# Plain attentions: DVE's shift ahead of addition and norm, query copies in pairs, a key part placed by DMA

## The chip, the cores and the metric

The kernel runs on one core of one Trainium2 chip. The metric is device time in microseconds (us). The engines are PE (matmuls), DVE (VectorE), ACT (ScalarE), POOL (GpSimd) and SP, which issues all DMAs. Each has its own queue of instructions and works through it in order; between engines there are only semaphores, written by hand here.

## The reference, cut to what matters

Four layers work on x (8 blocks of 128 tokens, width 128): cross-attention on a context of the same size, then a feed-forward part, each on a layer-normed input and added back.

```
x = x + L0_attention(norm(x), ctx)      # no projections
x = x + L0_ffn(norm(x))                 # ternary weights, quantised inputs
x = x + L1_attention(norm(x), ctx)      # q, k, v, out projected, with biases
x = x + L1_ffn(norm(x))                 # 8 experts, top 2, with a capacity
x = x + L2_attention(norm(x), ctx)      # each query keeps its 32 best keys
x = x + L2_ffn(norm(x))                 # experts choose tokens
x = x + L3_attention(norm(x), ctx)      # as L1, with a temperature per head
x = x + L3_ffn(norm(x))                 # 8 experts, all computed, top 2 kept

attention: scores = q k^T / sqrt(8), softmax over 128 keys, times v; 16 heads of width 8
```

"Plain attentions" are those of layers 0, 1 and 3.

## The kernel before, in words

Everything lives in SBUF; x stays in `x_res`. The stages follow each other: attn0, bit0, attn1, moe1 interleaved with attn2, the choice of tokens (ecr2, ec2), attn3, moe3. A plain attention runs over the 8 blocks b, and inside a block over four head groups g of four heads. It is software-pipelined: `step(b)` of each engine's `attention` does the heads of block b, prepares the queries of block b + 2 (LAG is 2) and finishes block b - 2 (or b - 1). Steps run from 0 to 9.

For one head group: PE multiplies queries by keys into S_BANK (L870, 512 columns, four heads side by side, since `k_st` holds the keys masked per head in its index j = 0 to 3). DVE takes the row maximum (L2075) and subtracts it into `p_sb` (L2083, the "shift"). ACT takes the exp (L1569). PE turns the weights (L975), ACT copies them out (L1575), PE multiplies them by the values (L986). After four groups ACT copies the result (L1581), PE turns it back into W_BANK, which is bank 2 (L1006), DVE divides (reciprocal L2105, product L2111, giving `on`), PE turns and projects (L1014, L1018) and DVE adds to x (L1945; in attn0, which has no projection, L1942).

For the queries of block b + 2: DVE normalises (`scaled`, L1917, giving `xn`), PE turns `xn` into A_BANK (L836), ACT copies it (L1517), PE makes the queries of four groups in A_BANK (L843), ACT copies them to `qb` with the bias (L1528, four instructions; L1525, one, in attn0), POOL splits `qb` into a high and a low half in `q_st` (L605, L608), and PE may score. `turn_input` waits for `qb` of the block before, as the copies read the bank that it writes. Statistics for the block after (L2097, L2108, L2116) and POOL's `pow` (L582) lie between. In a step POOL first waits for `xn` of b + 2, then splits b + 1.

The order of the instructions on an engine is that of the code in its `step`; nothing reorders it. A wait holds up all that stands behind it on its engine.

Attention 3's keys come from DRAM (`key_parts`) unmasked into `k_part` and are placed into `k_st` by multiplication with `head_mask`: j = 0 by DVE (`place_first`), j = 1 by ACT between the experts' work, j = 2 and 3 by ACT in `place_rest`, for blocks 0 to 3 ahead of the attention and for blocks 4 to 7 inside its steps 0 and 1. The reason for masking anew is that `places`, the storage of `k_st`, holds `selT` (j = 0), `picks` (j = 2) and the token parts `x_parts` and `x_rest` (j = 3) during the choice of tokens. Keys of attentions 1 and 2 are placed by DMAs of 8 rows each, which leave the other rows zero.

## Time and profile before

| | |
|---|---|
| median of 3 runs | 754.17 us (752.36 to 755.68) |
| the profiled execution | 753.33 us, of which the span of instructions is 751.5 us |
| PE busy | 597.1 us (79%) |
| DVE busy | 578.8 us (77%) |
| ACT busy | 507.4 us (68%) |
| POOL busy | 297.5 us (40%) |
| attn0, about | 24 to 95 us |
| attn1, about | 139 to 205 us |
| choice of tokens, about | 476 to 564 us |
| attn3, about | 564 to 626 us |

The span is what lies between the first and the last instruction; what is left of the execution's time lies around it. Busy shares are means over stages with very different limits, so they tell little about a change inside one stage; the views below are of single stretches.

### The profile page before, as it was taken

Reading aid. Unit: us, or ns where it says so; the run is one execution under the profiler, and the core shown is the slowest. Engines: PE = TensorE matmul, PEld = TensorE weight load, DVE = VectorE, ACT = ScalarE, POOL = GpSimd, SP = SyncE. Lnnn points to the kernel's source line nnn. Section 1 sums busy time; section 2 is a strip of 40 time slices with the busy share of each in tenths; the row PEclk is TensorE's granted clock in tenths of the full one; section 3 lists DMA queues with packets and bytes.
Section 4 is the critical chain, followed back from the end, with each engine's and each line's share of the span. In section 5 each row is a group of like instructions: output and inputs, shape, how many; then the busy total and the mean of one; then the engine's idle time right before and its main releaser. Section 6 shows DMA issues by size and latency. Waiting matters only on the chain. (4 is left out here: it accounts for less than half of the span.)

```text
span 751.5 us, 16018 instructions
## 1 busy us (share of the span) xinstructions
PE 597.1 (79%) x5147; PEld 488.6 (65%) x5150; DVE 578.8 (77%) x2623; ACT 507.4 (68%) x1104; POOL 297.5 (40%) x383
## 2 busy tenths in 40 slices
PE   6589868799898777777777653545987999999998
PEld 5466523566697666666666532334985668999998
DVE  8989899788627999999999999767458884333332
ACT  7478745689546787887878732210868887877785
POOL 7744101544035676777767674220015530000000
PEclk9789989899999999999999955555999999999999
DMA  4232375732300000000000110000060000000000
GB/s 141 33 47 15 59 230 98 213 60 40 57 1 2 1 1 2 1 2 2 1 1 2 44 59 12 0 0 1 2 225 1 1 3 1 5 5 8 6 5 8
DMA packets 37154, 26.20 MB, mean 35 GB/s; under 512 B 11286, under 2 KB 30798, under 8 KB 37071
## 3 DMA queue, kind: packets, MB, share of 16 engines
q1 hardware_dynamic: 37071, 25.18, 14.1%
q8 instruction: 42, 0.69, 0.4%
q14 instruction: 41, 0.34, 0.1%
HBM read 19.92 MB, written 3.67 MB: 31 GB/s over the span
## 5 line engine op out<-in xcount | busy, mean ns | idle before, releaser
L2217 DVE MATCH_REPLACE8 sb_shared<-sb_v,sb_shared 128x128 f32<-128x128 f32 x512 | 135.1, 273 | 0.0
L582 POOL TENSOR_TENSOR sb_rstd<-sb_ve,sb_minus_half 128x1 f32<-128x1 f32 x48 | 27.2, 567 | 217.0 <-DVE sb_ve L1912 204.1
L2211 DVE MAX8 sb_v<-sb_shared 128x8 f32<-128x128 f32 x512 | 110.0, 276 | 0.2 <-ACT sb_shared L1662 0.2
L1137 PE MATMUL bank<-sb_w,sb_hT 128*128 128x128 f32 x512 | 71.3, 283 | 34.9 <-ACT sb_id_rep L1671 33.4
L1137 PEld LDWEIGHTS bank<-sb_w,sb_hT 128*128 128x128 f32 x512 | 64.3, 196 | 39.4 <-ACT sb_hT L1640 38.9
L1768 ACT ACTIVATE sb_k_part<-bank,sb_b_col 128x128 f32<-128x128 f32 x256 | 70.5, 388 | 25.2 <-PE bank L937 25.1
L2331 DVE SCALAR_TENSOR_TENSOR sb_x_res<-bank,sb_gates,sb_x_res 128x128 f32<-128x128 f32 x64 | 22.4, 351 | 68.8 <-PE bank L1298 68.6
L1575 ACT COPY sb_pt_sb<-bank 128x512 f32<-128x512 f32 x96 | 57.1, 595 | 25.2 <-PE bank L975 24.3
L2083 DVE TENSOR_TENSOR sb_p_sb<-bank,sb_mx 128x512 f32<-128x512 f32 x96 | 66.8, 696 | 5.8 <-DVE sb_mx L2075 0.5
L904 PE MATMUL bank<-sb_ctx_tok,sb_w 128*128 128x128 f32 x512 | 69.6, 280 | 0.0
L2075 DVE TENSOR_REDUCE sb_mx<-bank 128x4 f32<-128x512 f32 x96 | 65.4, 681 | 5.4 <-PE bank L870 5.1
L937 PE MATMUL bank<-sb_xnT,sb_w 128*128 128x128 f32 x512 | 68.8, 278 | 0.0
L1569 ACT ACTIVATE sb_p_sb<-sb_p_sb 128x512 f32<-128x512 f32 x96 | 61.8, 644 | 9.8 <-DVE sb_p_sb L2083 9.6
L1298 PE MATMUL bank<-sb_w,sb_k_part 128*128 128x128 f32 x512 | 67.2, 275 | 0.2 <-ACT sb_k_part L1768 0.2
L904 PEld LDWEIGHTS bank<-sb_ctx_tok,sb_w 128*128 128x128 f32 x512 | 63.2, 194 | 2.5 <-issue 2.4
L937 PEld LDWEIGHTS bank<-sb_xnT,sb_w 128*128 128x128 f32 x512 | 62.2, 192 | 1.0
L1298 PEld LDWEIGHTS bank<-sb_w,sb_k_part 128*128 128x128 f32 x512 | 62.1, 192 | 0.4 <-ACT sb_k_part L1768 0.4
L975 PE MATMUL bank<-sb_ident,sb_p_sb 128*128 128x128 f32 x384 | 59.5, 279 | 0.0
L870 PE MATMUL bank<-sb_k_st,sb_q_st 128*128 128x512 f32 x96 | 49.3, 513 | 8.5 <-DVE sb_p_sb L2083 3.6
L640 POOL TENSOR_TENSOR sb_x_res<-sb_x_res,sb_id_rep 128x128 f32<-128x128 f32 x64 | 29.3, 458 | 64.6 <-ACT sb_id_rep L1671 64.3
L975 PEld LDWEIGHTS bank<-sb_ident,sb_p_sb 128*128 128x128 f32 x384 | 48.5, 143 | 8.0 <-issue 2.1
L649 POOL TENSOR_SCALAR sb_shared<-sb_shared 128x512 f32<-128x512 f32 x31 | 46.4, 1497 | 0.0
(337 smaller groups left out, 1393.1 us busy)
## 6 DMA issues: line engine op xcount, KB each, us to landing
sb_w<-in_L_ffn_w SPq DMA_DIRECT2D x16, 256.0 KB, 5.5
sb_k_st<-key_parts SPq DMA_DIRECT2D x64, 64.0 KB
sb_w<-in_L_ffn_W SPq DMA_DIRECT2D x16, 256.0 KB, 4.5
key_parts<-sb_k_part SPq DMA_DIRECT2D x6, 512.0 KB, 7.4
sb_k_part<-key_parts SPq DMA_DIRECT2D x4, 512.0 KB, 8.2
sb_k_st<-sb_k_part SPq DMA_DIRECT2D x48, 32.0 KB
sb_w<-in_L_ffn_W_down SPq DMA_DIRECT2D x2, 456.0 KB
sb_w<-in_L_ffn_W_up SPq DMA_DIRECT2D x1, 682.0 KB
```

Source lines behind the costliest of these rows:

```text
L904: ins = pe.matmul(inner_bank(b, e)[:, P * c:P * (c + 1)], w1[:, e, P * c:P * (c + 1)], m_xnT[:, b, :], start=True, stop=True)
L937: ins = pe.matmul(S_BANK[e % 4][:, P * c:P * (c + 1)], w1[:, e, P * c:P * (c + 1)], xnT[:, p, :], start=True, stop=True)
L975: ins = pe.transpose(PT_BANK[g % 2][:, P * j:P * (j + 1)], p_sb[:, g, j, :], ident[:, :])
L1137: ins = pe.matmul(Y_BANK[1][:, 0:D], hT[:, e % 2, c, :], w2[:, e, c, :], start=(c == 0), stop=(c == NC - 1))
L1298: ins = pe.matmul(Y_BANK[e3 % 2][:, 0:D], hT3[:, e3 % 4, c, :], w2[:, e3, c, :], start=(c == 0), stop=(c == NC - 1))
L1569: act.activation(flat, flat, ACT.Exp, scale=C).then_inc(s["p"], 1)
L1575: act.copy(pt_sb[:, g % 2, :, :].rearrange("p j k -> p (j k)"), PT_BANK[g % 2][:, :]).then_inc(s["pt"], 1)
L1768: ins = act.activation(hT3[:, e % 4, c, :], S_BANK[e % 4][:, P * c:P * (c + 1)], ACT.Gelu, bias=b1_col[:, e, c:c + 1])
L2075: return own.mark(dve.tensor_reduce(mx[:, g, :], scores, AX, ALU.max))
L2083: dve.tensor_tensor(p_sb[:, g, :, :], scores, mx[:, g, :].unsqueeze(2).to_broadcast([P, GH, P]), ALU.subtract).then_inc(s["sx"], 1)
L2211: found[j] = own.mark(dve.max(v8[:, r, j, rnd, :], src[:, r, j, :]))
L2217: ins = dve.match_replace(sel[:, r, j, :], v8[:, r, j, rnd, :], src[:, r, j, :], TAKEN)
```

## The change

DVE: in a step's g = 0 the shift comes directly behind the maximum, then the reciprocal, then `scaled`; in g = 3 the shift comes ahead of the addition. PE: from block 2 on the input is turned into W_BANK, without a wait for `qb` (block 2 keeps it) but, from block 4 on, with one for `on` of four blocks before; the wait for `qb` moves to the query products. ACT: the four query copies become two in g = 3 and two in the next step's g = 0, ahead of the input copy. Keys: j = 3 of attention 3 is placed by four DMAs from `key_parts` behind attention 2's last scores; ACT places j = 2 for all eight blocks ahead of the attention, nothing inside it. `x_parts` and `x_rest` move beside `wu2`, in the storage of `w2`. PE waits for attn0's `xnT` of block 3 ahead of the turned ternary weights, as these use W_BANK too.

```diff
+        beside = early[:, NEG * F2:NC * E * D]
+        x_rest = beside[:, 0:B * XP]
+        x_parts = beside[:, B * XP:B * XP + 3 * B * XP // 2].bitcast(BF16).rearrange("p (i n) -> p i n", i=3)
...
+            sp.wait_ge(s["s_ps"], of("attn2", "s_ps", B - 1, NG))
+            for part in range(NPART):
+                lo = GW * part + DK * (GH - 1)
+                source = key_parts[2, part % 2, :, :].rearrange("(g j d) t -> j d g t", g=NG, j=GH)
+                sp.dma_start(k_st[lo:lo + DK, GH - 1, :, :, :].rearrange("p g b k -> p g (b k)").bitcast(F32),
+                             source[GH - 1]).then_inc(k3_placed, 16)
+
             sp.wait_ge(up_ps, NEG)
...
             def turn_input(ph, b, p):
                 pe.wait_ge(s["xn"], of(ph, "xn", b))
-                if ph == "attn1" and b == LAG:
-
-                    pe.wait_ge(kc_low, UNITS)
-
-                pe.wait_ge(s["qb"], of(ph, "qb", b, 0))
-                pe.transpose(A_BANK[:, 0:P], xn[:, p, :], ident[:, :]).then_inc(s["xnT_ps"], 1)
+                if b <= LAG:
+                    pe.wait_ge(s["qb"], of(ph, "qb", b, 0))
+                if b >= 2 * LAG:
+                    pe.wait_ge(s["on"], of(ph, "on", b - 2 * LAG))
+                to = W_BANK if b >= LAG else A_BANK
+                pe.transpose(to[:, 0:P], xn[:, p, :], ident[:, :]).then_inc(s["xnT_ps"], 1)
...
                 pe.wait_ge(s["xnT"], of(ph, "xnT", b))
+                if b >= LAG and 0 in groups:
+
+                    pe.wait_ge(s["qb"], of(ph, "qb", b, 0))
+                    if ph == "attn1" and b == LAG:
+                        pe.wait_ge(kc_low, UNITS)
...
                     if ph == "attn3":
+                        pe.wait_ge(k3_placed, 16 * NPART)
...
                 def turn_ternary():
                     pe.wait_ge(wb_ready, 3)
+                    pe.wait_ge(s["xnT"], of("attn0", "xnT", LAG + 1))
...
-                if j1 == GH:
+                if j1 == GH - 1:
                     ins.then_inc(k_masked, 1)
...
-                place_keys(b, 2, GH)
+                place_keys(b, 2, GH - 1)
...
                         if g == 1 and has(2):
-                            copy_input(ph, b + 2, p)
+                            copy_input(ph, b + 2, p, W_BANK[:, 0:P])
...
                         if g == 3 and has(2):
-                            copy_queries(ph, b + 2, p)
+                            copy_queries(ph, b + 2, p, groups=range(2))
+                        if g == 0 and b >= 1 and has(1) and layer is not None:
+                            copy_queries(ph, b + 1, 1 - p, groups=range(2, NG))
...
-                        if g in (1, 3) and ph == "attn3" and isinstance(b, int) and b < 2:
-                            place_rest(HB + 2 * b + g // 2)
...
-                for b in range(HB):
+                for b in range(B):
                     place_rest(b)
...
                         if has(0):
                             n = maximum(b, g)
-                        if g == 0 and has(2):
-                            scaled(ph, b + 2, p).then_inc(s["xn"], 1)
                         if g == 1 and has(3):
                             if before:
                                 hold(dve, s["x"], of(before, "x", b + 3))
                             m = own.mark(dve.bn_stats(stats[:, q, :], xb_of(b + 3)))
+                        if has(0):
+                            shift(b, g, n)
                         if g == 3 and has(-2) and layer is not None:
                             add(ph, b - 2, p, R_BANK)
-                        if has(0):
-                            shift(b, g, n)
                         if g == 0 and has(-2):
                             dve.wait_ge(s["oq_ps"], of(ph, "oq_ps", b - 2))
                             o = W_BANK[:, :].rearrange("p (h v) -> p h v", h=NH)
                             r = own.mark(dve.reciprocal(rden[:, p, :], o[:, :, DK]))
+                        if g == 0 and has(2):
+                            scaled(ph, b + 2, p).then_inc(s["xn"], 1)
```

## Rows read from the trace of the kernel before

**Rows 1.** Windows, attn1 and attn0: us, busy PE, PEld, DVE, ACT, POOL, clock, DMA.
```profile
164.00:171.00 7.00, 6.70 (x70) 4.92 (x69) 6.28 (x16) 6.24 (x17) 3.73 (x6) 1.00 0.46 72
58.40:64.90 6.50, 6.49 (x66) 4.56 (x65) 6.22 (x16) 5.55 (x12) 3.25 (x5) 1.00 0.09 9
```

**Rows 2.** Chain of waits, attention 3: start, us, work.
```profile
593.99 0.28 ACT sb_pt_sb L1575
...
595.00 1.14 ACT sb_qb L1528 x4
```

**Rows 3.** Timeline, attn1, a full turn: start, us, engine, line, operation [idle before].
```profile
161.82 1.04 POOL L605 TENSOR_TENSOR sb_q_st<-sb_qb,sb_one 128x512 fp32r<-128x512 f32 x1 [0.55 <-ACT sb_qb L1528]
...
163.31 0.61 PE L843 MATMUL bank<-sb_xnT,sb_wq_rep 128*128 128x128 f32 x4
...
165.57 0.48 PE L870 MATMUL bank<-sb_k_st,sb_q_st 128*128 128x512 f32 x1
...
167.56 0.60 PE L975 MATMUL bank<-sb_ident,sb_p_sb 128*128 128x128 f32 x4
...
168.53 0.61 ACT L1575 COPY sb_pt_sb<-bank 128x512 f32<-128x512 f32 x1
...
168.81 0.30 PE L836 MATMUL bank<-sb_ident,sb_xn 128*128 128x128 f32 x1 [0.30 <-ACT sb_qb L1528]
...
169.00 0.67 ACT L1569 ACTIVATE sb_p_sb<-sb_p_sb 128x512 f32<-128x512 f32 x1
...
169.53 0.30 ACT L1517 COPY sb_xnT<-bank 128x128 f32<-128x128 f32 x1
```

**Rows 4.** Timeline, attn3: query products that start out of a stall.
```profile
575.60 0.71 PE L843 MATMUL bank<-sb_xnT,sb_wq_rep 128*128 128x128 f32 x4 [0.26 <-ACT sb_xnT L1517]
```

**Rows 5.** Timeline, attn0, start of step 1: DVE and PE.
```profile
37.02 0.68 DVE L2075 TENSOR_REDUCE sb_mx<-bank 128x4 f32<-128x512 f32 x1
...
37.87 0.68 DVE L2083 TENSOR_TENSOR sb_p_sb<-bank,sb_mx 128x512 f32<-128x512 f32 x1
...
38.01 0.47 PE L836 MATMUL bank<-sb_ident,sb_xn 128*128 128x128 f32 x1 [3.29 <-DVE sb_xn L1917]
```

**Rows 6.** Timeline, DVE, attn1, end of step 5 and start of step 6.
```profile
179.70 0.29 DVE L1945 TENSOR_TENSOR sb_x_res<-bank,sb_x_res 128x128 f32<-128x128 f32 x1 [0.71 <-PE bank L1018]
...
180.51 0.68 DVE L2075 TENSOR_REDUCE sb_mx<-bank 128x4 f32<-128x512 f32 x1
181.29 0.69 DVE L2083 TENSOR_TENSOR sb_p_sb<-bank,sb_mx 128x512 f32<-128x512 f32 x1
```

**Rows 7.** Timeline, DVE and POOL beside each other, attn0 and start of attn1.
```profile
61.46 0.29 DVE L1942 TENSOR_TENSOR sb_x_res<-sb_x_res,sb_on 128x128 f32<-128x128 f32 x1
61.49 1.16 POOL L605 TENSOR_TENSOR sb_q_st<-sb_qb,sb_one 128x512 fp32r<-128x512 f32 x1 [2.21 <-issue]
...
68.01 1.04 POOL L605 TENSOR_TENSOR sb_q_st<-sb_qb,sb_one 128x512 fp32r<-128x512 f32 x1 [2.21 <-issue]
...
68.03 1.17 DVE L1942 TENSOR_TENSOR sb_x_res<-sb_x_res,sb_on 128x128 f32<-128x128 f32 x1
...
140.24 0.60 DVE L1917 TENSOR_SCALAR sb_xn<-sb_x_res,sb_mv,sb_rstd 128x128 f32<-128x128 f32 x1
...
140.84 1.27 POOL L608 TENSOR_TENSOR sb_q_st<-sb_qb,sb_q_st 64x512 fp32r<-64x512 f32 x1
```

**Rows 8.** Timeline, ACT's query copies: blocks 2 and 4 of attn1, then of attn3.
```profile
147.01 1.14 ACT L1528 ACTIVATE sb_qb<-bank,sb_bq_rep 128x128 f32<-128x128 f32 x4
...
160.61 1.14 ACT L1528 ACTIVATE sb_qb<-bank,sb_bq_rep 128x128 f32<-128x128 f32 x4
...
572.02 1.14 ACT L1528 ACTIVATE sb_qb<-bank,sb_bq_rep 128x128 f32<-128x128 f32 x4
...
588.07 1.14 ACT L1528 ACTIVATE sb_qb<-bank,sb_bq_rep 128x128 f32<-128x128 f32 x4
```

**Rows 9.** Timeline, SP's queue: loads that the new DMAs stand ahead of.
```profile
547.41 5.09 SPq L534 DMA_DIRECT2D sb_w<-in_L_ffn_W  x8
```

More of the change, by code:

```diff
@@ L221, in build @@
         picks = places[:, 2, :].bitcast(BF16).rearrange("p (e b t) -> p e b t", e=E, b=B)
-        x_parts = places[:, 3, 0:2 * B * P].bitcast(BF16)[:, 0:3 * B * XP].rearrange("p (i n) -> p i n", i=3)
-        x_rest = places[:, 3, 2 * B * P:2 * B * P + B * XP]
         y_first = pt_sb[:, :, :, :].rearrange("p a j k -> p (a j k)").bitcast(BF16)\
@@ L354, in build @@
         back_ps = sem("back_ps")
-        k3_first = sem("k3_first")
+        k3_first, k3_placed = sem("k3_first"), sem("k3_placed")
         dve_own, act_own, pool_own = sem("dve_own"), sem("act_own"), sem("pool_own")
@@ L1517, in copy_input, with copy_queries @@
                 act.copy(xnT[:, p, :], at).then_inc(s["xnT"], 1)
-            def copy_queries(ph, b, p, at=A_BANK):
+            def copy_queries(ph, b, p, at=A_BANK, groups=range(NG)):
                 layer = LAYER.get(ph)
@@ L1526, in copy_queries @@
                 else:
-                    for g in range(NG):
+                    for g in groups:
                         ins = act.activation(qb[:, P * g:P * (g + 1)], at[:, P * g:P * (g + 1)], ACT.Identity,
                                              bias=bq_rep[:, layer, g:g + 1])
-                    ins.then_inc(s["qb"], 1)
+                    if NG - 1 in groups:
+                        ins.then_inc(s["qb"], 1)
             def begin_attention(ph):
```

## The prediction

> **What bounds the kernel now.** I took the span apart by stages first and then looked only at the stages that the change touches: attention 0, attention 1 and attention 3, some 60 us each. The windows of one turn of their loop come first: in a stretch of 7.00 us of attention 1 PE is busy 6.70, DVE 6.28 and ACT 6.24 [rows 1]. No engine has room, so a turn is set either by PE alone or by a loop of waits that runs through several engines. The chain of waits says which: in each turn of attention 3 it leaves PE for ACT's copy of turned weights, goes through an exp to the four query copies (1.14 us), and back to PE's turn of the next input (L836) [rows 2]. The timeline shows the price: L836 stands 0.30 idle for `qb` because it writes into the bank that the copies read [rows 3]. A turn lasts 595.00 - 588.07 = 6.93 us [rows 2, 8]. Removing all of that idle time would leave PE's own 6.93 - 0.30 = 6.6.
>
> Attention 0 is different: DVE is busy 6.22 of 6.50 us [rows 1] and its query copy is a single one, so its input turn doesn't wait for `qb`. In attention 3 ACT also places keys during the first two turns: its query copies come at 572.02 and 588.07, 16.05 us for two turns, where attention 1, which does the same without them, takes 147.01 to 160.61, 13.60 us [rows 8].
>
> **The change part by part.** The sum is made against the profiled execution, 753.33 us (span 751.5). The median of the three timed runs is 754.17, so 0.84 above it; that much belongs to the measurement.
>
> *Key placing off ACT (gain 2.5).* Eight activations leave the first turns of attention 3; the price is read from the stage: 16.05 - 13.60 = 2.45 us [rows 8]. Ahead of the attention ACT still does eight placings (one for each of eight blocks instead of two for each of four), so nothing is gained or lost there. Four DMAs take their place, issued behind attention 2's last scores and ahead of the loads of L534; those start at 547.41 [rows 9], and the DMAs don't wait for them, so they are hidden by the whole token choice. The token parts move to free columns beside `wu2` at the same sizes: nothing. Bounds 1.5 to 2.7.
>
> *The turn without the wait for `qb` (gain 0.8).* L836 writes into W_BANK now and goes ahead. What is late next? The second pair of query copies stands on ACT behind the exp of g = 0 and ahead of the copy of the turned input (L1517), and PE's query products (L843) wait for that. The new loop: PE from L843 (163.31) to the end of the turned weights of g = 0 (167.56 + 0.60 = 168.16) is 4.85 us; L843 starting out of a stall lasts 0.71 instead of 0.61, so 4.95 [rows 3, 4]. Then ACT: weights copied 0.47 (168.53 to 169.00), exp 0.53 (169.00 to 169.53), two query copies about 0.5 (half of four), input copied 0.30, and two hand-overs of 0.05 [rows 2, 3]. Sum 6.85. So a turn falls by 0.08 and not by 0.3: five turns in each of two attentions give 0.8. If the copies cost their full 0.57 the turn is 6.92 and the gain nothing; if they lie beside other work altogether, the turn is PE's 6.6 and the gain 10 x 0.33 = 3.3.
>
> *Shift ahead of the addition (gain 0.8).* In the last turn with new queries DVE stands 0.71 idle for the output product before the addition, and the shift of g = 3 stands behind it [rows 6]. The shift can now run in that gap. In the full turns this gains nothing, as PE sets them; in the turns behind them (no new input, DVE without idle) the lead is kept. But the addition also covered the distance that a shift needs behind its maximum (180.51 to 181.29 = 0.78 with nothing between [rows 6], 0.1 more than the maximum itself, where instructions otherwise start some 0.1 before the end of the last one), so each such turn pays 0.2 back. I take 0.4 for each of attentions 1 and 3; bounds 0 and 0.7 each.
>
> *Normalised input behind the shift, start of attention 0 (loss 0.8).* Turn 1 is set by PE: L836 waits for DVE's `xn` until 38.01, after 3.29 idle, and behind it in PE's queue stand the scores, the turned weights, the ternary weights and all of the turn [rows 5]. DVE's maximum starts at 37.02 and the shift at 37.87. In the new order the shift comes at 37.02 + 0.78 = 37.80, `xn` at about 38.4 and ends near 38.75: PE starts 0.75 later. Turn 0 hides it. Bounds 0.5 and 1.0.
>
> *The same edit in attention 0's full turns (loss 0.25).* DVE is the bound there. Maximum to shift was 0.85 with `xn` between [rows 5], now 0.78 and `xn` is paid by itself, partly between reciprocal and product, which needed a distance too: about +0.08 in three turns. PE's turn of the input has slack for `xn` here.
>
> *Who holds DVE up (loss 1.5).* Instructions of DVE that read and write SBUF stop while POOL works: the addition of attention 0 that starts at 68.03, 0.02 behind POOL's first half of the split (68.01), lasts 1.17 us; the one at 61.46, 0.03 ahead of POOL's 61.49, lasts 0.29 [rows 7]. DVE's turn grows by 0.08 and POOL starts from ACT's copy, so this second addition falls behind POOL's start and pays 0.88; one turn earlier it is even. I take 0.7, bounds 0 and 1.8. In attention 1's turn 0 `xn` took 0.60 and ended as POOL's first half did (140.84); 0.77 later it meets the second half, 140.84 to 142.11 [rows 7], and ends there: up to 1.4 late, of which ACT's exp, now earlier, gives some back. I take 0.8, bounds 0 and 1.4. The Trainium skill, page "SBUF — State Buffer", section "Who interferes with whom", says that a DVE instruction with two SBUF inputs contends with a GpSimd instruction that reads SBUF, and that whichever starts first holds the shared port for the whole instruction. The trace agrees (1.17 against 0.29), and the rule speaks against this change, which moves DVE's instructions into POOL's. Without it, by durations alone, this part would be 0 and the sum 1.5 us lower.
>
> *Added waits.* PE waits for `on` of four blocks before ahead of L836: DVE's product comes soon behind the shift of g = 0, before PE gets there. The split on POOL starts only when the second pair is copied, and the scores of the next block wait for it. That loop: PE from the scores (165.57) to 168.16 is 2.59, ACT 0.47 + 0.53 + 0.57, POOL 1.04 + 1.27, hand-overs 0.3: 6.8 us [rows 3, 7]. It lies just under 6.85 and costs nothing, but nothing is left over. The wait for `xnT` ahead of the ternary weights is met in time.
>
> Sum: -2.5 - 0.8 - 0.8 + 0.75 + 0.25 + 0.7 + 0.8 = -1.6 us. 753.33 - 1.6 = **751.7 us**.
>
> **The rivals.** *A. PE alone sets the turn.* If ACT gets the second pair in without holding the input copy, a turn is 6.6 us: 2.5 us more gain, 749.2. For it: PE is busiest of all [rows 1]. Against it: ACT's fixed order, in which the pair stands ahead of the input copy.
>
> *B. The port, slower.* One mechanism, VectorE held by POOL, in attention 0: each of the four full turns pays 0.88 for its addition, instead of the 0.7 in all that I took (+2.8), and attention 1's start pays its 1.4 (+0.6): 751.7 + 3.4 = 755.1. It decides once two more turns than I took are held. This is also where the rule of the Trainium skill's page above leads, if every addition starts behind POOL. Against it: POOL waits for ACT's query copy, and a held turn moves that back too.
>
> *C. The split is late.* If POOL's split takes 0.3 longer than its rows, the second loop is 7.1 us instead of 6.85: ten turns give back 2.5, 754.2.
>
> *D. The key placing does not do what it says:* were attention 3's slow start due to something else than those activations, its 2.45 us stay, 754.2.
>
> **How the numbers follow.** My forecast 751.7 has 0.55, A 0.2, B 0.12, C 0.08, D 0.05. The measurement can tell about 0.5% (3.8 us) from no change. Only A, and the forecast with all its good ends, come near that: faster 0.2. B with the attentions' gains at zero would be slower by that much: 0.05. The rest, 0.75, is no difference. The ends of all terms give about 746.7 and 756.3; they don't meet at once, so the range for 8 in 10 is 748.5 to 755.0, which takes in A, C and D and most of the 0.84 between this execution and the median.
>
> **What would show it.** Attention 3's first three query copies as far apart as attention 1's (2.45 less). The idle time ahead of L836 gone, and a new one ahead of L843, released by L1517; a turn of 6.85. The shift of g = 3 ahead of the addition and no 0.71 idle. L836 in turn 1 of attention 0 near 38.8. One more addition of attention 0 near 1.2 us. I am wrong if the turn is 6.6 (A), if three or more additions are long (B), if the scores of g = 0 wait for POOL (C), or if PE waits for `k3_placed`.

## The result, and the profile after

| | before | after |
|---|---|---|
| median of 20 runs each | 754.62 us (752.36 to 755.99) | 749.77 us (748.72 to 754.84) |
| profiled execution | 753.33 us, span 751.5 | 750.00 us, span 748.3 |

The ratio after to before is 0.9942, 95% interval 0.9932 to 0.9953: the kernel is 0.58% faster, 4.4 us of 754.6. That lies inside the range of the prediction (748.5 to 755.0, centre 751.7), but just beyond the 0.5% up to which I had called it no difference (chance 0.75, against 0.2 for faster). (The two medians alone are 4.85 apart, the means 4.4.) The sum forecast 1.6 us; the two profiled executions differ by 3.3, since that of the kernel before was 1.3 below its median and that of the changed kernel 0.2 above.

Line numbers of the changed kernel are a little higher: L836 is L844 now, L843 L856, L870 L884, L975 L989, L1006 L1021, L1014 L1029, L1581 L1597, L1528 L1543, L1517 L1532, L1917 L1933, L1942 L1958, L605 and L608 are L613 and L616, L2075 and L2083 are L2091 and L2099.

A "turn" below is one pass of the loop over blocks. Windows of the changed kernel, a turn of attention 0 and one of attention 1, with the columns of [rows 1]:

```profile
58.40:64.90 6.50, 6.49 (x69) 4.55 (x65) 6.15 (x16) 5.55 (x12) 3.23 (x5) 1.00 0.07 5
163.98:170.81 6.83, 6.83 (x69) 4.92 (x68) 6.35 (x16) 6.19 (x16) 3.60 (x6) 1.00 0.40 64
```

The turn of attention 1 is 6.83, and the profile counts no idle time of PE in it. That is too kind to PE: its ends are modelled. The timeline of that turn shows what it waits for:

```profile
163.16 0.62 ACT L1543 ACTIVATE sb_qb<-bank,sb_bq_rep 128x128 f32<-128x128 f32 x2
163.66 0.27 ACT L1532 COPY sb_xnT<-bank 128x128 f32<-128x128 f32 x1
163.68 0.33 PE L1029 MATMUL bank<-sb_ident,sb_on 128*128 128x128 f32 x1
163.98 0.71 PE L856 MATMUL bank<-sb_xnT,sb_wq_rep 128*128 128x128 f32 x4
164.45 0.48 PE L884 MATMUL bank<-sb_k_st,sb_q_st 128*128 128x512 f32 x1
164.97 1.28 POOL L616 TENSOR_TENSOR sb_q_st<-sb_qb,sb_q_st 64x512 fp32r<-64x512 f32 x1
166.34 0.47 PE L884 MATMUL bank<-sb_k_st,sb_q_st 128*128 128x512 f32 x1
```

The copy of the turned input ends at 163.66 + 0.27 = 163.93, and PE's query products start 0.05 behind it. Between L1029 and L856 lie 0.30, where the kernel before had 0.16 (163.31 - 163.15):

```profile
163.15 0.33 PE L1014 MATMUL bank<-sb_ident,sb_on 128*128 128x128 f32 x1
```

And the first products take 0.71, not 0.61, as behind a stall [rows 3, 4]. So the loop through `xnT` sets the turn, and by these two differences about 0.25 of PE's time in it is waiting (an estimate). The second loop closes as tightly: POOL's split ends at 166.25, the scores that need it start at 166.34.

In attention 3 the query copies of blocks 2 and 4 (first pairs) come 13.50 us apart, against 16.05 in [rows 8]:

```profile
571.68 0.62 ACT L1543 ACTIVATE sb_qb<-bank,sb_bq_rep 128x128 f32<-128x128 f32 x2
...
585.18 0.62 ACT L1543 ACTIVATE sb_qb<-bank,sb_bq_rep 128x128 f32<-128x128 f32 x2
```

The start of attention 0's step 1, where [rows 5] had L836 at 38.01:

```profile
37.61 0.68 DVE L2091 TENSOR_REDUCE sb_mx<-bank 128x4 f32<-128x512 f32 x1
38.39 0.69 DVE L2099 TENSOR_TENSOR sb_p_sb<-bank,sb_mx 128x512 f32<-128x512 f32 x1
39.00 0.34 DVE L1933 TENSOR_SCALAR sb_xn<-sb_x_res,sb_mv,sb_rstd 128x128 f32<-128x128 f32 x1
39.39 0.48 PE L844 MATMUL bank<-sb_ident,sb_xn 128*128 128x128 f32 x1 [3.13 <-DVE sb_xn L1933]
```

0.78 from maximum to shift, 0.61 from shift to the normalised input: as forecast. The other 0.6 is the stage's own start, which was late in this execution: ACT's query copy ahead of it comes at 34.54 instead of 33.94.

Then two things that I had forecast otherwise. VectorE and POOL in attention 0, the turn in which [rows 7] had an addition of 1.17:

```profile
69.71 0.29 DVE L1958 TENSOR_TENSOR sb_x_res<-sb_x_res,sb_on 128x128 f32<-128x128 f32 x1
69.72 1.18 POOL L613 TENSOR_TENSOR sb_q_st<-sb_qb,sb_one 128x512 fp32r<-128x512 f32 x1 [2.21 <-DVE sb_xn L1933]
```

The addition is ahead by 0.01 and takes 0.29; POOL's instruction is the longer one. No addition of attention 0 is held any more. And the start of attention 1:

```profile
140.06 1.27 POOL L616 TENSOR_TENSOR sb_q_st<-sb_qb,sb_q_st 64x512 fp32r<-64x512 f32 x1
140.26 1.15 DVE L1933 TENSOR_SCALAR sb_xn<-sb_x_res,sb_mv,sb_rstd 128x128 f32<-128x128 f32 x1
...
141.47 0.47 PE L844 MATMUL bank<-sb_ident,sb_xn 128*128 128x128 f32 x1 [2.37 <-DVE sb_xn L1933]
```

Here the normalised input starts 0.20 behind POOL's second half and ends 0.08 behind its end (141.41 and 141.33). From block 1's to block 2's query copy it takes 147.98 - 137.35 = 10.63 us, where the kernel before took 147.01 - 138.14 = 8.87.

### The profile page after: what moved, and what is told of

Its sections match the earlier page's. It is cut to its first block and busy times, and to the rows that moved or that the text cites. A ratio compares the mean times of both kernels' runs of the same rounds, so it can differ in the third digit from the quotient of the medians.

```text
span 748.3 us, 16045 instructions
## 1 busy us (share of the span) xinstructions
PE 601.6 (80%) x5150; PEld 491.8 (66%) x5150; DVE 577.7 (77%) x2623; ACT 503.2 (67%) x1096; POOL 296.5 (40%) x383
## 5 line engine op out<-in xcount | busy, mean ns | idle before, releaser
L2099 DVE TENSOR_TENSOR sb_p_sb<-bank,sb_mx 128x512 f32<-128x512 f32 x96 | 66.2, 690 | 8.8 <-DVE sb_mx L2091 0.5
L2091 DVE TENSOR_REDUCE sb_mx<-bank 128x4 f32<-128x512 f32 x96 | 65.3, 680 | 6.6 <-PE bank L884 6.0
L989 PE MATMUL bank<-sb_ident,sb_p_sb 128*128 128x128 f32 x384 | 60.9, 283 | 0.0
L989 PEld LDWEIGHTS bank<-sb_ident,sb_p_sb 128*128 128x128 f32 x384 | 49.5, 146 | 8.3 <-issue 2.7
L884 PE MATMUL bank<-sb_k_st,sb_q_st 128*128 128x512 f32 x96 | 49.5, 518 | 5.7 <-POOL sb_q_st L616 3.4
```

The costliest lines, as they stand in the source:

```text
L884: pe.matmul(S_BANK[g % 2][:, :], q_st[:, p, P * g:P * (g + 1)], k_st[:, :, g, bass.ds(b, 1), :].rearrange("p j b k -> p j (b k)"), start=T ...
L989: ins = pe.transpose(PT_BANK[g % 2][:, P * j:P * (j + 1)], p_sb[:, g, j, :], ident[:, :])
L2091: return own.mark(dve.tensor_reduce(mx[:, g, :], scores, AX, ALU.max))
L2099: dve.tensor_tensor(p_sb[:, g, :, :], scores, mx[:, g, :].unsqueeze(2).to_broadcast([P, GH, P]), ALU.subtract).then_inc(s["sx"], 1)
```

## The experiments

Times of single stages are read from the profiles by two marks: ACT's copies of the output products (`oT`, eight in an attention) and its query copies (`qb`). "Attention 0's eight copies" is the distance from the first `oT` copy to the last.

**keys_only.** The kernel before with the key placing alone.

```diff
-                        if g in (1, 3) and ph == "attn3" and isinstance(b, int) and b < 2:
-                            place_rest(HB + 2 * b + g // 2)
+            sp.wait_ge(s["s_ps"], of("attn2", "s_ps", B - 1, NG))
+            for part in range(NPART):
...
+                sp.dma_start(k_st[lo:lo + DK, GH - 1, :, :, :].rearrange("p g b k -> p g (b k)").bitcast(F32),
+                             source[GH - 1]).then_inc(k3_placed, 16)
```

> The kernel before with the key placing alone changed (fourth head part by DMA, token parts beside wu2, no placing in attention 3's turns). My theory: attention 3's query copies of blocks 2 and 4 come 13.6 us apart instead of 16.05, all the rest as before: 2.5 us less than before (ratio 0.9967). Rival 'the placings are not what held the turns up': 16.05 stays, ratio 1.000. Rival 'the four DMAs are late': PE waits for k3_placed ahead of attention 3's first scores, and some of the 2.5 comes back there.

Measured 0.9962 (0.9948 to 0.9976), median 750.71. ACT's query copies of blocks 2, 3 and 4 in attention 3:

```profile
572.33 1.13 ACT L1537 ACTIVATE sb_qb<-bank,sb_bq_rep 128x128 f32<-128x128 f32 x4
578.96 1.13 ACT L1537 ACTIVATE sb_qb<-bank,sb_bq_rep 128x128 f32<-128x128 f32 x4
585.89 1.14 ACT L1537 ACTIVATE sb_qb<-bank,sb_bq_rep 128x128 f32<-128x128 f32 x4
```

13.56 us: the placings held the two turns up, and taking them away is over half of the whole gain. They also held the turn ahead of these two up a little: blocks 1 and 2 are 5.65 apart here, 5.84 in the kernel before. In the changed kernel the four DMAs are issued at 460.20, 87 us ahead of the next load.

**turn_only.** The kernel before with the turn alone: input into `W_BANK`, query copies in pairs, waits moved.

```diff
-                pe.wait_ge(s["qb"], of(ph, "qb", b, 0))
-                pe.transpose(A_BANK[:, 0:P], ...)
...
+                if b >= 2 * LAG:
+                    pe.wait_ge(s["on"], of(ph, "on", b - 2 * LAG))
+                to = W_BANK if b >= LAG else A_BANK
+                pe.transpose(to[:, 0:P], ...)
...
-                            copy_queries(ph, b + 2, p)
+                            copy_queries(ph, b + 2, p, groups=range(2))
+                        if g == 0 and b >= 1 and has(1) and layer is not None:
+                            copy_queries(ph, b + 1, 1 - p, groups=range(2, NG))
```

> The kernel before with the turn alone changed (input transposed into W_BANK, query copies in two pairs, waits moved). My theory, the loop PE to ACT to xnT to PE: a turn of 6.83 instead of 6.93 in attentions 1 and 3, ten turns, 1.0 us less than before (ratio 0.9987). Rival 'PE alone sets the turn': 6.6, 3.3 us less (0.9956). Rival 'the split on POOL, which starts 0.7 later after the second pair, becomes the bound': 7.0 or more, ratio over 1.000. The two slow turns of attention 3 (16.05 for two) stay.

Measured 1.0009 (0.9992 to 1.0026), median 754.22: nothing. The turn is 6.94 (`oT` copies at 160.88, 167.82, 174.77), and neither of my rivals had foreseen why. A turn of attention 1 in this kernel (its L2120 is the product that gives `on`, L1024 the output product, L1954 the addition, L2092 the shift):

```profile
170.57 0.29 DVE L2120 TENSOR_TENSOR sb_on<-bank,sb_rden 128x128 f32<-128x128 f32 x1
171.01 0.30 PE L836 MATMUL bank<-sb_ident,sb_xn 128*128 128x128 f32 x1 [0.32 <-DVE sb_on L2120]
...
174.46 0.49 PE L1024 MATMUL bank<-sb_wkvo_T,sb_onT 128*128 128x128 f32 x2
174.98 0.29 DVE L1954 TENSOR_TENSOR sb_x_res<-bank,sb_x_res 128x128 f32<-128x128 f32 x1 [0.60 <-PE bank L1024]
175.19 0.68 DVE L2092 TENSOR_TENSOR sb_p_sb<-bank,sb_mx 128x512 f32<-128x512 f32 x1
```

PE's input turn waits 0.32 for `on`, the wait that the change adds. VectorE is late with `on` because its shift of g = 3 stands behind the addition, and the addition waits 0.60 for PE's output product. That closes a loop: PE from L836 to L1024 3.45, to the addition 0.52, VectorE from there to `on` 2.54 (177.52 - 174.98, one turn later), to L836 0.44: 6.95.

**order_only.** The kernel before with VectorE's order alone.

```diff
                         if has(0):
                             n = maximum(b, g)
-                        if g == 0 and has(2):
-                            scaled(ph, b + 2, p).then_inc(s["xn"], 1)
...
+                        if has(0):
+                            shift(b, g, n)
                         if g == 3 and has(-2) and layer is not None:
                             add(ph, b - 2, p, R_BANK)
-                        if has(0):
-                            shift(b, g, n)
...
                             r = own.mark(dve.reciprocal(...))
+                        if g == 0 and has(2):
+                            scaled(ph, b + 2, p).then_inc(s["xn"], 1)
```

> The kernel before with VectorE's order alone changed (shift ahead of addition, statistics' product, and normalised input behind the reciprocal). My theory by the changed kernel's trace: the input turn of attention 0's turn 1 comes 1.4 later, most of it is won back by the end of attention 0 because no addition falls behind POOL's start (+0.3 there), attention 1's turn 0 loses 0.8 more (normalised input 1.15 long under POOL's second half instead of 0.60), the tails of attentions 1 and 3 gain 0.4 each: 0 to 1 us slower than before (ratio 1.000 to 1.0015). Rival 'order pays': the held additions that vanish and the tails are worth more than the late inputs, ratio 0.998 or less. With keys_only and turn_only it says whether the three parts add up to the 4.4 to 4.9 us of the whole change.

Measured 0.9986 (0.9973 to 0.9999), median 753.20: the other way than expected. Attention 0 starts as in the kernel before (first `oT` copy at 46.19 against 46.04), so the 1.72 by which the changed kernel's profile was late there was its own start, not the order: keys_only and turn_only, with the old order, have 47.81 and 47.74. Behind the start attention 0's eight copies take 44.42 us instead of 45.86. Two lines show the reason:

```profile
68.16 0.29 DVE L1942 TENSOR_TENSOR sb_x_res<-sb_x_res,sb_on 128x128 f32<-128x128 f32 x1
68.16 1.19 POOL L605 TENSOR_TENSOR sb_q_st<-sb_qb,sb_one 128x512 fp32r<-128x512 f32 x1 [2.20 <-DVE sb_xn L1917]
```

A tie, and VectorE has it; in the kernel before POOL led by 0.02 [rows 7], this addition took 1.17 and the next one 0.86. 0.88 + 0.57 = 1.45 is what the eight copies gain. But most of it is lost again at once, since VectorE now waits longer for the last small load ahead of attention 1's value copies:

```profile
88.03 0.43 SPq L434 DMA_DIRECT2D sb_bo_row<-in_L_xattn_bo  x1
...
92.37 1.68 DVE L1925 TENSOR_TENSOR sb_v_aug<-bank,sb_bv_row 128x128 f32<-128x128 f32 x8 [2.44 <-DMA sb_bo_row<-in_L_xattn_bo]
```

The kernel before stood 1.51 there:

```profile
92.73 1.67 DVE L1925 TENSOR_TENSOR sb_v_aug<-bank,sb_bv_row 128x128 f32<-128x128 f32 x8 [1.51 <-DMA sb_bo_row<-in_L_xattn_bo]
```

So order_only's wait is 0.93 longer. From the last `oT` copy of attention 0 to attention 1's query copy of block 1 it takes 47.35 us here, 46.24 in the kernel before, 45.18 in the changed kernel's first profile, where the loads were early. The stage in between has a spread of its own, though: keys_only and turn_only had no wait for these loads either, and took 46.33 and 46.31. Attention 1's turns stay at 6.93 with this order alone; the last three `oT` copies of attentions 1 and 3 come 0.36 sooner each (18.12 against 18.48 from the fifth to the last, 17.06 against 17.42).

**norm_early.** The changed kernel with the normalised input back ahead of the shift; the shift stays ahead of the addition.

```diff
+                        if g == 0 and has(2):
+                            scaled(ph, b + 2, p).then_inc(s["xn"], 1)
...
                         if has(0):
                             shift(b, g, n)
...
                             r = own.mark(dve.reciprocal(...))
-                        if g == 0 and has(2):
-                            scaled(ph, b + 2, p).then_inc(s["xn"], 1)
```

> The changed kernel with the normalised input (scaled) back ahead of the shift in the step's first slot; the shift stays ahead of the addition. My theory, the late input costs: PE's input turn in attention 0's turn 1 comes near 38.0 instead of 39.4 and attention 1's turn 0 gets its 0.8 back, and with it TensorE's clock sooner: 1 to 2 us less than the changed kernel (748 us, ratio to before 0.992 to 0.993). Rival 'the late input is won back anyway': additions of attention 0 are held by POOL again (about 0.9 each, one or two), and the time is that of the changed kernel, ratio 0.994 to 0.995.

Measured 0.9959 (0.9944 to 0.9974), median 751.21. The gain that I expected is not there; the ratio lies above the changed kernel's 0.9942, but the two intervals overlap. What the rival said of attention 0 came: L844 of step 1 is early again (38.01), but the two additions are 1.16 and 0.86 long and the eight copies take 45.88. The turns of attention 1 are 6.83 (153.96, 160.78, 167.60): that gain needs only the shift ahead of the addition.

The parts can now be added up. The three ratios measured alone, 0.9962, 1.0009 and 0.9986, multiply to 0.9957, or 3.2 us; the whole change gives 4.4. The difference has the sign and about the size of what turn and order give only together, though the intervals of the three parts, each 0.0013 to 0.0017 wide to either side, would also allow none.

**norm_late_attn0.** To part the two edits of the order: the kernel before, with the normalised input moved in attention 0 alone.

```diff
-                        if g == 0 and has(2):
+                        if g == 0 and has(2) and layer is not None:
                             scaled(ph, b + 2, p).then_inc(s["xn"], 1)
...
                             r = own.mark(dve.reciprocal(...))
+                        if g == 0 and has(2) and layer is None:
+                            scaled(ph, b + 2, p).then_inc(s["xn"], 1)
```

> The kernel before with one edit: in attention 0 alone the normalised input moves from ahead of the shift to behind the reciprocal. My theory, a tie between VectorE's addition and POOL's split: ahead, the addition starts 0.02 to 0.04 behind POOL in one turn and two additions are held, 0.88 + 0.57 = 1.45; behind, it starts with or ahead of POOL and none is: attention 0's oT copies 0 to 7 span 44.4 instead of 45.86. Of the 1.45 up to 1.3 is lost again where VectorE waits for the last small load ahead of attention 1's value copies, as in order_only: ratio 0.9980 to 0.9995. Rival 'it needs the moved shift too': the two additions stay long, 45.86, ratio 1.000.

The eight copies take 91.36 - 46.95 = 44.41, no addition is long. So the place of the normalised input decides the tie. The time is 1.0006 (0.9994 to 1.0018), median 754.25, where 0.9980 to 0.9995 was expected: by itself it brings nothing that can be measured. The wait for the small loads, which was to take part of the gain, is not in this profile, as the loads were early (the placing transfers start at 19.95). But the profiled execution, 751.59, is also the fastest of the twelve, so it doesn't show where the others lose the 1.45; that stays open.

**add_in_split.** Is it POOL that holds the addition? The changed kernel, with attention 0's addition moved into POOL's instruction.

```diff
+                        if g == 1 and has(-2) and layer is None:
+                            add(ph, b - 2, p, R_BANK)
...
-                        if g == 0 and has(-2) and layer is None:
-                            add(ph, b - 2, p, R_BANK)
```

> The changed kernel with attention 0's addition moved behind the maximum of g = 1, so that it starts some 0.6 after POOL's first half instead of just ahead of it. My theory, POOL's instruction holds a two-input SBUF instruction of DVE until it ends: each addition of the full turns lasts 0.5 to 0.8 instead of 0.29 and ends with POOL's first half; five of them, 1.5 to 2.5 us slower than the changed kernel at the end of attention 0, ratio 0.997. Rival 'the held additions of the kernel before have another cause': the additions stay 0.29 and the time that of the changed kernel, 0.994.

```profile
62.95 1.04 POOL L613 TENSOR_TENSOR sb_q_st<-sb_qb,sb_one 128x512 fp32r<-128x512 f32 x1 [2.24 <-DVE sb_xn L1933]
...
63.59 0.56 DVE L1958 TENSOR_TENSOR sb_x_res<-sb_x_res,sb_on 128x128 f32<-128x128 f32 x1
64.07 0.28 DVE L2113 BATCH_NORM_STATS2 sb_stats<-sb_x_res 128x6 f32<-128x128 f32 x1
64.08 1.28 POOL L616 TENSOR_TENSOR sb_q_st<-sb_qb,sb_q_st 64x512 fp32r<-64x512 f32 x1
```

The addition starts 0.64 into POOL's instruction, takes 0.56 instead of 0.29, and ends 0.16 behind it: held, in five turns out of five (0.50 to 0.68). So the mechanism is as expected, but not its price of 1.5 to 2.5 us: two turns are 0.1 longer each, and the eight copies take 44.48 instead of 44.41. Measured 0.9948 (0.9929 to 0.9966), close to the changed kernel's 0.9942 and well under the expected 0.997. A hold costs only what the stage cannot take up behind it.

**first_norm.** The changed kernel with the normalised input early in turn 0 of attentions 1 and 3 alone.

```diff
+                        if g == 0 and has(2) and b == 0 and layer is not None:
+                            scaled(ph, b + 2, p).then_inc(s["xn"], 1)
```

> The changed kernel with the normalised input ahead of the shift in turn 0 of attentions 1 and 3 alone (late everywhere else). My theory: in attention 1's turn 0 it starts before POOL's second half and takes 0.60 instead of 1.15, and the query copies of blocks 1 and 2 come 9 to 9.9 us apart (8.9 in the kernel before) instead of 10.63; attention 0 keeps its gain (no addition held): 0.8 to 1.7 us less than the changed kernel, ratio to before 0.992 to 0.993. Rival 'what is lost there is won back behind it': ratio 0.994 as the changed kernel.

Measured 0.9931 (0.991 to 0.9952), median 749.04, an interval that takes in the changed kernel's 0.9942. Blocks 1 and 2 are 9.35 apart, and attention 0 keeps its gain (44.43). But the normalised input doesn't take the expected 0.60. It starts just behind POOL's first half and is held by all of it:

```profile
140.12 1.04 POOL L613 TENSOR_TENSOR sb_q_st<-sb_qb,sb_one 128x512 fp32r<-128x512 f32 x1
140.15 1.10 DVE L1933 TENSOR_SCALAR sb_xn<-sb_x_res,sb_mv,sb_rstd 128x128 f32<-128x128 f32 x1
```

And the next run is quicker there without the edit.

**after_again.** The changed kernel itself once more.

> The changed kernel once more, beside the two others on the same chip, and with a second profile of it. Expected: ratio 0.994; attention 0's oT copies 0 to 7 span 44.4 and no addition is long, whatever the start of attention 0 is (46.0 to 47.8 for the first of them); turns of 6.83.

Measured 0.9948 (0.9933 to 0.9963), median 749.25; 44.41 for the eight copies, turns of 6.82 and 6.83. Attention 1's turn 0, without any edit, is 147.33 - 138.42 = 8.91 here:

```profile
140.82 0.34 DVE L1933 TENSOR_SCALAR sb_xn<-sb_x_res,sb_mv,sb_rstd 128x128 f32<-128x128 f32 x1
...
141.11 1.27 POOL L616 TENSOR_TENSOR sb_q_st<-sb_qb,sb_q_st 64x512 fp32r<-64x512 f32 x1
```

The normalised input is ahead of POOL's second half this time. The granted clock of TensorE differs too. Windows over turn 0 of attention 1 for after_again, for the changed kernel's first profile and for norm_early:

```profile
138.42:147.33 8.91, 6.98 (x39) 5.09 (x39) 7.65 (x17) 6.08 (x13) 5.16 (x9) 0.81 0.62 181
```
```profile
137.35:147.98 10.63, 8.26 (x37) 5.86 (x38) 8.45 (x16) 6.08 (x12) 5.18 (x9) 0.53 0.69 193
```
```profile
139.10:148.96 9.86, 8.70 (x35) 5.89 (x36) 7.70 (x16) 5.97 (x12) 5.63 (x10) 0.50 0.48 145
```

(0.5 is TensorE at 1.2 GHz, 1.0 at 2.4.) norm_early had nearly the same clock as the first profile, and its normalised input was held only by the end of POOL's first half (0.59, where 0.34 is free of POOL): 9.86 against 10.63, so the second half costs 0.77 more. The clock moves the turn as well: the kernel before and norm_early have the same order here and the same hold (0.60 and 0.59), and take 8.87 at 0.63 and 9.86 at 0.50; norm_late_attn0, whose code in this stage is that of before, takes 9.86 at 0.50 as well. All profiles together give four cases:

| normalised input | clock at the start of the turn | how long it takes | blocks 1 to 2 | seen in |
|---|---|---|---|---|
| early | lower | 0.59 to 0.60 | 8.87 to 9.87 | before, norm_early, norm_late_attn0 |
| early | higher | 1.05 to 1.10 | 9.22 to 9.35 | keys_only, turn_only, first_norm, last_whole, three_one, bias_early |
| late | lower | 1.14 to 1.15 | 10.62 to 10.63 | changed kernel, order_only, add_in_split, input_first |
| late | higher | 0.34 | 8.91 | after_again |

So the late place costs 0.77 where the clock is lower at the start and gains 0.4 where it is higher. Nor is after_again's quick turn all gain. The stage ahead, from attention 0's last addition to attention 1's first query copy, took 40.53 there at a mean clock of 0.87, and 39.54 at 0.91 in the first profile: of the 1.72 won in turn 0, 1.0 had been lost before it.

**last_whole.** first_norm, and the last block's four query copies in one go.

```diff
-                            copy_queries(ph, b + 2, p, groups=range(2))
+                            copy_queries(ph, b + 2, p, groups=range(NG) if b + 2 == B - 1 else range(2))
-                        if g == 0 and b >= 1 and has(1) and layer is not None:
+                        if g == 0 and b >= 1 and has(2) and layer is not None:
```

> first_norm, and the last block's four query copies in one go instead of in pairs. My theory: in attention 3's step behind the last full turn, the 0.75 that PE stands idle ahead of the scores for POOL's split goes (the split starts 1.5 earlier), 0.36 us less in attention 3 and 0 to 0.3 in attention 1, ratio 0.001 under that of first_norm at the most. Rival 'another wait ends last there': the step stays 6.6 and the ratio that of first_norm.

In the changed kernel's attention 3 PE waits for the split in the step behind the last full turn:

```profile
609.97 0.61 ACT L1597 COPY sb_oT_sb<-bank 128x512 f32<-128x512 f32 x1
...
610.45 0.50 PE L884 MATMUL bank<-sb_k_st,sb_q_st 128*128 128x512 f32 x1 [0.75 <-POOL sb_q_st L616]
...
616.60 0.58 ACT L1597 COPY sb_oT_sb<-bank 128x512 f32<-128x512 f32 x1
```

That step is 6.63; in last_whole it is 616.59 - 610.32 = 6.27, the 0.36 that was expected. In attention 1 nothing changes (6.16 + 7.21 against 6.22 + 7.15 in the two steps). The ratio, 0.9922 (0.9898 to 0.9946), can't tell 0.36 us from first_norm. In this execution VectorE stood 3.61 idle for the small loads behind attention 0, the longest wait of all profiles.

**input_first.** The changed kernel with the input copied ahead of the second pair.

```diff
-                        if g == 1 and has(2):
-                            copy_input(ph, b + 2, p, W_BANK[:, 0:P])
+                        if g == 0 and has(2):
+                            copy_input(ph, b + 2, p, W_BANK[:, 0:P])
                         if g == 0 and b >= 1 and has(1) and layer is not None:
```

> The changed kernel with ACT's copy of the turned input ahead of the second pair of query copies. Theory, two loops of nearly one length: PE's query products start 0.5 earlier, but the pair ends 0.3 later, POOL's split with it, and PE's scores of g = 0 wait for the split: a turn of 7.0 to 7.1 instead of 6.83, 2 to 2.5 us slower than the changed kernel, ratio to before 0.997. Rival 'POOL's loop has slack': the turn falls to PE's own 6.6, 2.3 us faster than the changed kernel, ratio 0.991. Rival 'DVE's loop sets 6.83': no difference, 0.994.

Measured 0.9965 (0.9946 to 0.9984), median 751.40, a turn of 6.96 (159.87, 166.83, 173.79), a little under the expected 7.0 to 7.1:

```profile
163.49 0.26 ACT L1532 COPY sb_xnT<-bank 128x128 f32<-128x128 f32 x1
163.64 0.64 ACT L1543 ACTIVATE sb_qb<-bank,sb_bq_rep 128x128 f32<-128x128 f32 x2
164.36 1.04 POOL L613 TENSOR_TENSOR sb_q_st<-sb_qb,sb_one 128x512 fp32r<-128x512 f32 x1 [1.55 <-ACT sb_qb L1543]
164.42 0.68 PE L856 MATMUL bank<-sb_xnT,sb_wq_rep 128*128 128x128 f32 x4
165.48 1.27 POOL L616 TENSOR_TENSOR sb_q_st<-sb_qb,sb_q_st 64x512 fp32r<-64x512 f32 x1
166.81 0.50 PE L884 MATMUL bank<-sb_k_st,sb_q_st 128*128 128x512 f32 x1
```

The input is there at 163.75, but the products still start at 164.42: they write into the bank that the pair reads, and the pair ends at 164.28. Pair, split and scores follow each other without a gap. So the second pair is what both loops share, and a shorter second group should shorten the turn; the next run tries that.

**three_one.** last_whole, with three query copies in the first group and one in the second.

```diff
-                            copy_queries(..., groups=range(NG) if b + 2 == B - 1 else range(2))
+                            copy_queries(..., groups=range(NG) if b + 2 == B - 1 else range(3))
-                            copy_queries(ph, b + 1, 1 - p, groups=range(2, NG))
+                            copy_queries(ph, b + 1, 1 - p, groups=range(3, NG))
```

> last_whole with the query copies split three and one instead of two and two. Theory, the copies behind the exp of g = 0 hold the input copy up: one copy (0.27) instead of two (0.50) stands there, the first group grows by 0.25 and delays the copy of turned weights by 0.1, so a turn is 6.83 - 0.1 = 6.7 and 1 us is gained in ten turns: ratio to before 0.991 to 0.992. Rival 'the first group then delays the chain of exp and weights by all of its 0.25': turn 6.83 or more, ratio that of last_whole (0.9922) or above.

Turns of 6.67 in attention 1 and 6.69 in attention 3 (588.11, 594.80, 601.50), median 747.22. The expected 0.1 a turn was 0.15. The ratio is 0.9925 (0.9902 to 0.9947), wide, with single runs from 745.87 to 750.78.

**bias_early.** three_one, with attention 1's value bias as a load of its own ahead of the small ones.

```diff
+            sp.dma_start(bv_row[:, 0, :], a["L1_xattn_wv_b"].partition_broadcast(P), ...).then_inc(ld_bias, 16)
-                small(bv_row[:, i, :], a[v].partition_broadcast(P))
+                if i:
+                    small(bv_row[:, i, :], a[v].partition_broadcast(P))
-                                dve.wait_ge(ld_small, SMALL)
+                                dve.wait_ge(ld_bias, 16)
                                 values(1, (A_BANK, R_BANK))
```

> three_one, and the value bias of attention 1 is loaded by a transfer of its own ahead of the other small loads; VectorE waits for that one instead of for all of them. Theory: where the gain of attention 0 was lost, VectorE stood 1.3 to 3.6 idle ahead of the value copies for the last small load (1.92 in three_one); that idle time goes, the last two additions of attention 0 come 5.9 to 6.1 apart instead of 7.4, and the query copy of block 1 in attention 1 comes some 1.3 sooner behind attention 0: ratio to before 0.990 to 0.992. Rival 'the load is not what holds it up, or the reciprocal behind attention 0 waits for the same loads instead': the distance stays 7.4, or moves to a wait behind the last addition, ratio 0.9925 as three_one.

```profile
86.74 0.29 DVE L1962 TENSOR_TENSOR sb_x_res<-sb_x_res,sb_on 128x128 f32<-128x128 f32 x1
...
89.97 1.67 DVE L1945 TENSOR_TENSOR sb_v_aug<-bank,sb_bv_row 128x128 f32<-128x128 f32 x8
...
92.68 0.29 DVE L1962 TENSOR_TENSOR sb_x_res<-sb_x_res,sb_on 128x128 f32<-128x128 f32 x1
93.50 0.18 DVE L2625 RECIPROCAL sb_itemp_rep<-sb_temp_rep 128x4 f32<-128x4 f32 x1 [0.53 <-DMA sb_bo_row<-in_L_xattn_bo]
```

The wait ahead of the value copies is gone, the last two additions are 5.94 apart instead of 7.43, and 0.53 of the wait has moved behind them. The query copy of block 1 comes 46.73 behind attention 0's last `oT` copy instead of 47.41: 0.7 of the expected 1.3. Measured 0.9888 (0.9871 to 0.9905), median 746.50: the fastest of all, 8.4 us under the kernel before by this ratio, nearly twice the gain of the change. That is 2.8 us under three_one, more than the profile's 0.7 explains. As the two intervals just touch, how much of it is the load is not shown.

## Why the prediction was right or wrong

The time was in the range. The sum of 1.6 is well short of the measured 4.4 all the same, and by stages most of the distance is one term with the wrong sign. The terms in us, negative where time is gained:

| term | forecast | shown | by |
|---|---|---|---|
| key placing | -2.5 | -2.7 | keys_only, 13.56 for 16.05 and 5.65 for 5.84 |
| full turns | -0.8, ten of 0.08 | -0.75, eight of 0.1, with the shift only | turn_only, norm_early |
| last steps, attention 1 | -0.4 | -0.37 | order_only, norm_early |
| last steps, attention 3 | -0.4 | 0 | -0.36, given back to POOL's split |
| start of attention 0 | +0.75 | +0.15 | order_only, one pair of profiles |
| its full turns | +0.25 | 0 | spacing 6.52 as before |
| additions held, attention 0 | +0.7 | -1.45 | order_only, norm_late_attn0 |
| start of attention 1 | +0.8 | +0.77 or -0.4, by the clock | norm_early, after_again, first_norm |
| start of attention 3 | none | +0.15 | 5.81 for 5.66 in norm_early |
| wait for small loads | none | -1.1 to +2.1 | after, last_whole |

With the start of attention 1 at 0.77 and the loads at 0 the right column adds up to -4.2, near the measured 4.4. These two are choices, made by no run: both vary from one execution to the next of the same code. And norm_late_attn0 shows that the 1.45 of attention 0 need not reach the kernel's time. So the agreement of the sum is in part luck; what the runs show is the single rows.

**Key placing off ACT.** Right, size and place; the DMAs were hidden.

**The turn without the wait for `qb`.** The loop that I summed to 6.85 is 6.83 and is released where I said (L856 by L1532). What failed is the sentence in "Added waits" that `on` is there before PE gets there. It is so only with the shift ahead of the addition. And so the sentence that this second edit "gains nothing in the full turns" failed too: either edit alone leaves 6.93 or 6.94, both together give 6.83. I had worked out each loop with the other edit already in. The total of 0.8 is right by luck: I counted five turns in each attention at 0.08, but the first of them, from block 2 to block 3, was 6.66 in the kernel before and is 6.65 now, so only four gain, about 0.1 each.

**Shift ahead of the addition.** Right for the last steps of attention 1. In attention 3 the pairs take it back: the 0.75 of PE ahead of L884 is the split loop that I had found at 6.8, "nothing left over". It was in the full turns, but not in the step behind them. That was the wait of rival C, at one place instead of ten.

**Start of attention 0.** The input turn came 0.77 later, as worked out (38.78 in order_only against 38.01). The step that failed is that all behind it in PE's queue comes as much later. The scores next in the queue write into the bank that the shift reads, and started at 38.60, 0.05 behind its end; with the new order they start at 38.91. So 0.31 was lost and 0.15 was left at the first `oT` copy. I had named what PE waits for first, not what it waits for next. The 0.15 itself is no firmer than the spread of this stretch: from the query copy at 33.9 to the first `oT` copy it takes 12.10 in the kernel before, 12.27 in order_only, but 12.52 in norm_early, which has the old place, and 12.21 in last_whole, which has the new one.

**Who holds VectorE up, attention 0.** Mechanism right, sign wrong. I moved the next addition 0.08 later by adding up durations and left POOL where it was; in fact the order moved the addition from 0.02 to 0.04 behind POOL to a tie or 0.01 ahead. The difference was below what durations of a hundredth can carry, and the bounds that I gave (0 to 1.8) left out that the two held additions of the kernel before could vanish. The Trainium skill's page "SBUF — State Buffer", section "Who interferes with whom", says that the order of issue decides which of the two blocks. The trace agrees in who is held: the addition takes 1.17 with POOL first, and with VectorE first it takes 0.29 while POOL's half takes 1.18 instead of 1.04. I used the rule only for its losses.

**Start of attention 1.** Right where it happens: the normalised input is 1.15 long behind POOL's second half, and that costs 0.77. I hadn't seen that it is conditional. With TensorE at its higher level VectorE's first instruction of the turn starts 0.74 behind the query copy of block 1 (139.16 - 138.42), at the lower one 1.25 (138.60 - 137.35), while POOL's second half starts 2.7 behind it in both; 0.5 decides whether the late place is ahead of it. By the same 0.5 the early place falls into POOL's first half at its start (held to 1.10) or in its middle (0.60). And the clock moves the stage by up to another 1.0, which a comparison of one profile each puts down to the change.

**What the prediction didn't have at all** is the wait for the small loads. It stood in the trace of before (1.51 idle) and had nothing to do with any edited line. It took back 0.93 of attention 0's 1.45 in order_only. In the first profile of the changed kernel it was absent, since SP's placing had started at 20.47 instead of 22.79; keys_only and turn_only, whose code up to there is that of before, started as early (20.66 and 20.60). So its length follows the start of the execution as well as the edits.

## What to carry to other kernels

When a change removes one wait of a loop, work out every other loop through the same instruction in its state before the change and after it: here two edits of 0 each made 0.75 together. Where two engines meet within 0.1 us of each other, the profile of before can't tell who will be first after a change; put both outcomes into the range, also the one in which a hold that is there now goes. And ahead of counting a gain, look for the next wait for a transfer behind that stage: here one for a whole group of loads took 0.93 of 1.45 back, where one load was needed. And read a short stage from several executions of both kernels: attention 1's first turn came out in four ways, by the place of one instruction and by the clock.

## What the runs showed of the hardware

- An addition of VectorE (two inputs from SBUF) that starts 0.02 to 0.04 us behind POOL's 128x512 instruction is held until that ends (1.15 to 1.17 instead of 0.29), in all four kernels with the old place of the normalised input; at a tie or 0.01 to 0.02 ahead it is 0.29 in all others but add_in_split, and POOL's 1.04 becomes 1.17 to 1.19, 0.13 to 0.15 more.
- A tensor-scalar instruction of VectorE with one SBUF tensor (the normalised input) is held as well: 1.15 when it starts 0.20 behind POOL's 64x512 instruction, 1.10 when it starts 0.02 to 0.03 behind the 128x512 one and 0.59 when 0.53 behind it, 0.34 when it starts 0.29 ahead.
- From the end of the last small load's issue (88.46) to VectorE's start behind it (92.37) lie 3.9 us in order_only.
- The same code starts its first train of placing transfers between 19.95 and 22.88 us in different executions.
